# A two-layer decoder: three weight chunks of the last mixture split on ScalarE and VectorE behind the heads of the second cross attention, instead of on GpSimd beside them

## The chip, the cores and the metric

One Trainium2 chip. The same program runs on 8 cores at once, each core with its own 128 tokens in the late stages; no core waits for another. The metric is the time of the slowest core in microseconds (us). Engines are named as in the profile: PE (TensorE matmuls), PEld (TensorE weight loads), DVE (VectorE), ACT (ScalarE), POOL (GpSimd), SP (the queue that issues nearly all loads).

## The reference, cut to what matters

Two decoder layers, each with self attention, cross attention and a mixture of experts, each behind a layer norm and added to `x`. The change touches the end of layer 1: the cross attention and the mixture.

```
# cross attention (image: 257 context rows, text: 767), 16 heads of 32
img_x = attention(q, k_img, v_img)
txt_x = attention(q, k, v)              # softmax(q k / sqrt(32)) v
x = x + linear(txt_x + img_x, o_w, o_b)
# mixture: 8 experts, top 2, and a shared expert, hidden size 256
xf = layernorm(x)
scores = sigmoid(xf @ gate_w.T)
top_scores, sel_idx = top_k(scores, 2)
# for the two picked experts e (scaled by their score):
h = silu(xs @ w1[e].T) * (xs @ w3[e].T);  routed += h @ w2[e].T
shared = (silu(xf @ ws1.T) * (xf @ ws3.T)) @ ws2.T
x = x + shared + routed
```

## The kernel before

**Weights as two parts.** Matmuls run in fp32r. For accuracy each weight chunk is used as a high part (the value cast to fp32r) and a low part (the value minus the high part), and a product is three matmuls per block of 128: high by high, high by low, low by high (`product`, L447). A chunk is loaded by SP (`load_chunk`, L382) into a landing place, then "split": the high part by `split_hi` (a cast on POOL or DVE, L422) or `split_hi_act` (ACT, L429), the low part by `split_lo` (a subtraction with two SBUF inputs on POOL or DVE, L436). A chunk of the mixture named `F1h{e}` holds expert e's up weights (128x2048, 1 MB), `F1d{e}` its down weights (128x1024, 0.5 MB); e = 8 is the shared expert.

**Landing places.** `load_chunk` waits until the chunk that had the place before is split, high and low (L379, L380). F1h0, F1h2 and F1h6 land in RAW[0], F1h1, F1h3 and F1h7 in RAW[1], F1h4, F1h5 and F1h8 in VB (free once the values of the cross attention are used), the even F1d in CT, the odd in MR. So F1h3's load waits for the split of F1h1, F1h6's for that of F1h2, F1d2's for that of F1d0. SP issues in a fixed order: F1h0, F1d0, F1d1, keys of heads 8 to 11, F1h1, keys of heads 12 to 15, F1h2 (`x1_sp`); F1h3, a wait for the last attention product, F1h4, F1h5, then F1d2, F1h6, F1d3, F1h7, F1d4, F1h8 and F1d5 to F1d8 (`f1_sp`).

**The loop over 16 heads** (`x1_pe`, `x1_dve`, `x1_act`). For head h, PE computes scores into two banks (L2299), DVE takes the minimum of the image and text parts (L2424, two reductions), ACT the exponentials with their sums (L2469), DVE the reciprocal (L2431) and then scales the probabilities with two `tensor_scalar` from SBUF to SBUF (L2434), PE turns them (L464), ACT copies them out of PSUM (L2450), and PE multiplies them with the values for two heads at a time (L2323). PE may run two heads of scores ahead.

**Beside the loop** POOL splits X1o, F1h0, F1h1, F1h2 and F1d0, each as high then low (`x1_pool`).

**Behind the loop**, in each engine's order: ACT takes the high part of the attention output (L2472), then in `f1_act` splits F1h3, takes the high part of the turned layer norm (`ln_hi`, L469), splits F1d1, and goes on to the router's sigmoid. DVE takes the low part of the attention output (L2439), adds the output product to X (`add_to_x`, L540), and in `f1_dve` does the norm's statistics (L496), the normed row (L516), `split_lo` of F1h3, `ln_lo` (L474), `split_lo` of F1d1, the router. PE keeps itself busy with matmuls of zeros (`keep_warm`, L256), runs the output product (12 matmuls), turns the normed row, runs the router's product and then the products of the experts in order.

Of the kernel before, what the change touches and what calls it, by code (L numbers as in the profile page):

```python
# [107 lines left out]
def decoder(nc, a, out, counts):  # L108
    with ExitStack() as ctx:
# [115 lines left out]
        def mark(name, key, by=1):  # L225
            counts.mark(name, key, by)
            return sem(name), by

        def when(name, key):
            return sem(name), counts.value(name, key)  # L230
# [27 lines left out]
        def bank(key):  # L258
            return PS[bank_of[key]]
# [7 lines left out]
        def frees(key):  # L267
            assert key not in freed_keys, key
            freed_keys.add(key)
            return sem(f"freed{bank_of[key]}"), 1  # L270
# [65 lines left out]

        ON_POOL = ("A1o0", "A1o1", "X1o", "F1h0", "F1h1", "F1h2", "F1d0")
        ON_SCALAR = ("X1k", "X1v", "X1ki", "A1kv", "A1q0", "A1q1")  # L340

        def hi_sem(chunk):
# [82 lines left out]
        def split_hi_act(act, chunk):  # L425
            act.wait_ge(*when(raw_sem(chunk), chunk))
            if slot_free(chunk):
                act.wait_ge(*filled(slot_free(chunk)))
            act.activation(slot_view(chunk)[:, 0, 0:blocks_of(chunk)], raw_place(chunk)[1], ACT.Copy).then_inc(  # L429
                *split_mark(hi_sem(chunk), chunk, None))  # L430

        def split_lo(eng, chunk, part=None, hi_whole=False):
            n, cols = blocks_of(chunk), columns(part)
            eng.wait_ge(*when(hi_sem(chunk), chunk if part is None or hi_whole else (chunk, part)))
            dst, hi = slot_view(chunk)[:, 1, 0:n, cols], slot_view(chunk)[:, 0, 0:n, cols].bitcast(F32)
            eng.tensor_tensor(dst, raw_place(chunk)[1][:, :, cols], hi, ALU.subtract).then_inc(  # L436
                *split_mark(lo_sem(chunk), chunk, part))
# [19 lines left out]
        def grid(ps):  # L457
            return ps.rearrange("p (g n) -> p g n", g=KB)
# [65 lines left out]
        def ln_lo(v, s, t):  # L524
            turned_lo(v, (s, "T", t), XT[:, 1, :, t * P:(t + 1) * P], XT[:, 0, :, t * P:(t + 1) * P])
# [9 lines left out]
        def add_to_x(v, t, key, scale=None):  # L535
            v.wait_ge(*filled(key))
            ps = bank(key)
            v.wait_ge(*when(*x_key[t]))
            if scale is None:
                ins = v.tensor_tensor(X[:, t, :], ps, X[:, t, :], ALU.add)  # L540
            else:
                ins = v.scalar_tensor_tensor(out=X[:, t, :], in0=ps, scalar=scale, in1=X[:, t, :],
                                             op0=ALU.mult, op1=ALU.add)
            ins.then_inc(*frees(key))
            x_key[t] = (f"freed{bank_of[key]}", key)
# [1851 lines left out]
        def x1_dve(v):  # L2397
            ln_stats(v, "X1", OWN)
            for part in range(KB // 2, KB):
                split_lo(v, "X1q", part, hi_whole=True)  # L2400
            ln_xn(v, "X1", OWN, [OWN])
            v.wait_ge(*row_ready("o_b"))
            v.wait_ge(*when("xn", ("X1", OWN)))
            v.tensor_tensor(X[:, OWN, :], X[:, OWN, :], row("o_b"), ALU.add).then_inc(*mark("x_bias", 0))
            x_key[OWN] = ("x_bias", 0)
            x1_dve_values(v, QJOB - 1)
            ln_lo(v, "X1", OWN)
            x1_dve_rows(v, QJOB)
            x1_dve_normed(v, QJOB)
            x1_dve_queries(v)  # L2410
            x1_dve_values(v, TEXT_JOBS)

            v.wait_ge(*filled(("X1", "qT", 1)))
            x1_query_heads(v.tensor_copy, 1)

            for i in range(NH + 1):
                if i == 1:
                    v.wait_ge(*filled(("X1", "qT", 3)))
                    x1_query_heads(v.tensor_copy, 3)
                if i < NH:  # L2420
                    for j in range(2):
                        v.wait_ge(*filled(("X1", "s", i, j)))
                    for part, cols in PARTS:
                        ins = v.tensor_reduce(low[:, part, i:i + 1], x1_scores(i)[:, cols], AX.X, ALU.min)  # L2424
                    ins.then_inc(*mark("x1_low", i))
                if i:

                    h = i - 1
                    for j in range(2):
                        v.wait_ge(*freed(("X1", "s", h, j)))  # L2430
                    v.reciprocal(einv[:, :, h:h + 1], esum[:, :, h:h + 1]).then_inc(*mark("v_step", ("x1_inv", h)))  # L2431
                    v.wait_ge(*when("v_step", ("x1_inv", h)))
                    for part, cols in PARTS:
                        ins = v.tensor_scalar(x1_probs(h)[:, cols], x1_probs(h)[:, cols], einv[:, part, h:h + 1], None,  # L2434
                                              ALU.mult)
                    ins.then_inc(*mark("x1_probs", h))
            v.wait_ge(*when("x1_pv", NH // 2 - 1))
            v.wait_ge(*when("x1_hi", 0))
            v.tensor_tensor(XT[:, 1, :, 0:P], grid(bank(("X1", "acc"))), XT[:, 0, :, 0:P].bitcast(F32),  # L2439
                            ALU.subtract).then_inc(*frees(("X1", "acc")))  # L2440
            add_to_x(v, OWN, ("X1", "y"))

        def x1_act_turned(act, h):
# [8 lines left out]
        def x1_act(act):  # L2452
            ln_hi(act, "X1", OWN, "A1")
            x1_act_square(act, QJOB)
            x1_act_queries(act)
            for m in (0, 2):
                act.wait_ge(*filled(("X1", "qT", m)))
                x1_query_heads(act.activation, m, ACT.Copy)
            for i in range(NH + 2):
                if i >= 2:  # L2460
                    x1_act_turned(act, i - 2)
                if i < NH:
                    act.wait_ge(*when("x1_low", i))
                    if i >= 2:
                        act.wait_ge(*filled(("X1", "pT", i - 2, 1)))

                    for part, cols in reversed(PARTS):
                        act.wait_ge(*filled(("X1", "s", i, 1)))
                        act.activation(x1_probs(i)[:, cols], x1_scores(i)[:, cols], ACT.Exp, bias=low[:, part, i:i + 1],  # L2469
                                       scale=-1.0, accum_out=esum[:, part, i:i + 1]).then_inc(*frees(("X1", "s", i, part)))  # L2470
            act.wait_ge(*when("x1_pv", NH // 2 - 1))
            act.activation(XT[:, 0, :, 0:P], grid(bank(("X1", "acc"))), ACT.Copy).then_inc(*mark("x1_hi", 0))  # L2472

        def x1_pool(pool):
            ln_pool(pool, "X1", OWN)
            x1_pool_norm(pool, QJOB)
            for chunk in ("X1o", "F1h0", "F1h1", "F1h2", "F1d0"):
                split_hi(pool, chunk)
                split_lo(pool, chunk)

# [65 lines left out]
        def f1_dve(v):  # L2546
            ln_stats(v, "F1", OWN)
            ln_xn(v, "F1", OWN, [OWN])
            split_lo(v, "F1h3")
            ln_lo(v, "F1", OWN)  # L2550
            split_lo(v, "F1d1")
            router_dve(v, "F1")
            v.wait_ge(*when("scores", "F1"))
            for e in range(NE + 2):
                if e <= NE:
                    key = ("F1", "h", e)
                    v.wait_ge(*filled(key))
                    v.wait_ge(*when("silu", e))
                    if e >= 2:
                        v.wait_ge(*filled(("F1", "aT", e - 2)))  # L2560
                    v.scalar_tensor_tensor(out=PB[:, 2 + e % 2, 0:256], in0=bank(key)[:, 256:512], scalar=SCR[:, 0, e:e + 1],
                                           in1=PB[:, e % 2, 0:256], op0=ALU.mult, op1=ALU.mult).then_inc(*frees(key))
                if e:
                    key = ("F1", "aT", e - 1)
                    v.wait_ge(*when("hi", key))
                    v.wait_ge(*filled(key))
                    v.tensor_tensor(f1_rows(e - 1, 1), bank(key)[:, 0:256], f1_rows(e - 1, 0).bitcast(F32),
                                    ALU.subtract).then_inc(*frees(key))
                if e + 4 <= NE:
                    split_lo(v, f"F1h{e + 4}")  # L2570
                if 1 <= e and e + 1 <= NE:
                    split_lo(v, f"F1d{e + 1}")
            add_to_x(v, OWN, ("F1", "d"))
# [279 lines left out]
```

## Time and profile before

| | us |
|---|---|
| Median of 3 runs | 756.77 |
| The three runs | 755.13, 756.77, 792.38 |
| Profiled execution | 755.4 |
| Its span, core 2, the slowest | 753.7 |
| Spans of cores 0 to 7 | 739.3, 740.1, 753.7, 748.7, 745.5, 744.4, 734.7, 739.6 |

How to read it: the page and all answers are of core 2 unless a core is named. The span runs from the first to the last instruction. The loop over heads runs from about 629 to 696 us, the output product to 700, the mixture from there to the end. A wait in brackets behind a row is the idle time of the engine before that instruction, with what ended it.

### The profile page before, as it was taken

The page shows a single profiled execution, that of the slowest core. Times are in us where ns is not written, and L with a number is a line of the kernel's source. Part 1 is how long each engine was busy: PE and PEld are TensorE (multiplying, and loading weights), DVE is VectorE, ACT ScalarE, POOL GpSimd, SP SyncE. Part 2 cuts the span into 40 slices and gives each one's busy share as a digit, 9 for nine tenths or more (in the row PEclk, how much of TensorE's full clock was granted, in tenths as well). Part 3 has the DMA queues.
Part 4 walks back from the last instruction along what each step waited for, and adds up shares of the span by engine and source line. Part 5 has one row for each costly group of instructions (what it writes and reads, how often), then busy time and mean ns, then how long its engine had stood idle before and what let it go on. Part 6 is the DMA issues. An engine that isn't in the chain of part 4 may idle for free.

```text
span 753.7 us, 9244 instructions; the slowest of 8 cores (734.7 to 753.7 us)
## 1 busy us (share of the span) xinstructions
PE 639.4 (85%) x3161; PEld 485.0 (64%) x3161; DVE 521.7 (69%) x817; ACT 341.9 (45%) x530; POOL 197.8 (26%) x145
## 2 busy tenths in 40 slices
PE   6977989999998986889999999703947996779998
PEld 3865545778876765668888888502834474557676
DVE  6894556656369784588988988569447557885494
ACT  5022647602233342377777777411214603656473
POOL 5752204312232143000034331061036007340000
PEclk7987979999999997868888889855977998989999
DMA  6377597212041265999999614470295253830742
GB/s 201 113 218 233 153 275 226 70 64 71 1 139 44 102 188 196 290 329 308 335 301 324 232 39 148 168 258 0 70 251 181 57 112 111 210 128 1 280 138 72
DMA packets 53366, 125.02 MB, mean 166 GB/s; under 512 B 8184, under 2 KB 28184, under 8 KB 44872
## 3 DMA queue, kind: packets, MB, share of 16 engines
q1 hardware_dynamic: 46856, 103.71, 44.8%
q0 software_dynamic: 4304, 16.78, 6.6%
q10 hardware_dynamic: 2160, 3.93, 1.4%
q8 instruction: 26, 0.43, 0.2%
q14 instruction: 20, 0.16, 0.1%
HBM read 112.93 MB, written 19.66 MB: 176 GB/s over the span
## 4 chain that ended last, share of the span: by engine, by line
PE 54%; DVE 13%; issue 10%; DMA 8%; POOL 5%; ACT 5%; SPq 3%; POOLq 0%; DVEq 0%; ACTq 0%
PE PSUM L447 36%; PE PSUM L464 5%; PE PSUM L770 2%; DMA RAW<-weights_in 2%; PE PSUM L736 2%; POOL f_rows_in L1397 2%; PE PSUM L758 1%; POOL QS L1407 1%; DVE WR L422 1%; ACT WR L429 1%; DMA VB<-weights_in 1%; DMA KS<-k_hl 1%; DVE XT L474 1%; PE PSUM L950 1%; PE PSUM L2091 1%
## 5 line engine op out<-in xcount | busy, mean ns | idle before, releaser
L447 PE MATMUL PSUM<-WR,XT 128*128 128x512 f32 (+1 forms) x744 | 192.7, 416 | 6.6 <-DVE XT L474 6.0
L447 PEld LDWEIGHTS PSUM<-WR,XT 128*128 128x128 f32 x744 | 149.9, 209 | 37.4 <-issue 7.8
L464 PE MATMUL PSUM<-ident,PB 128*128 128x128 f32 x300 | 51.4, 312 | 47.6 <-DVE PB L521 26.0
L447 PE MATMUL PSUM<-WR,SRC 128*128 128x512 f32 x336 | 85.2, 408 | 4.4 <-DVE XT L474 3.5
L436 POOL TENSOR_TENSOR WR<-RAW,WR 128x2048 fp32r<-128x2048 f32 (+1 forms) x21 | 71.5, 3417 | 64.5 <-DVE WR L422 64.1
L464 PEld LDWEIGHTS PSUM<-ident,PB 128*128 128x128 f32 x300 | 40.6, 160 | 59.0 <-DVE PB L521 27.4
L447 PEld LDWEIGHTS PSUM<-WR,SRC 128*128 128x128 f32 x336 | 64.1, 195 | 18.9 <-issue 6.0
L469 ACT ACTIVATE XT<-PSUM 128x512 fp32r<-128x512 f32 x49 | 28.3, 597 | 65.7 <-PE PSUM L464 65.0
L819 DVE TENSOR_REDUCE nmx<-PSUM 128x1 f32<-128x384 f32 (+3 forms) x48 | 28.2, 598 | 30.1 <-PE PSUM L737 29.6
L447 PE MATMUL PSUM<-XT,WR 128*128 128x512 f32 x168 | 41.8, 411 | 4.8 <-issue 4.8
L447 PE MATMUL PSUM<-KS,XT 128*128 128x512 f32 x168 | 45.1, 423 | 0.0
L436 DVE TENSOR_TENSOR WR<-RAW,WR 128x2048 fp32r<-128x2048 f32 (+1 forms) x22 | 44.3, 2030 | 0.0
L530 POOL TENSOR_TENSOR rs<-rs,small 128x1 f32<-128x1 f32 x19 | 12.8, 672 | 109.2 <-DVE rs L509 94.7
L447 PEld LDWEIGHTS PSUM<-XT,WR 128*128 128x128 f32 x168 | 33.3, 200 | 12.4 <-issue 5.4
L447 PEld LDWEIGHTS PSUM<-KS,XT 128*128 128x128 f32 x168 | 34.9, 210 | 6.9
L429 ACT ACTIVATE WR<-RAW 128x2048 fp32r<-128x2048 f32 x18 | 34.3, 1907 | 7.4 <-DMA RAW<-weights_in 7.4
L474 DVE TENSOR_TENSOR XT<-PSUM,XT 128x512 fp32r<-128x512 f32 x49 | 32.4, 686 | 5.2 <-ACT XT L469 5.1
L910 ACT ACTIVATE PB<-PSUM 128x512 f32<-128x512 f32 (+2 forms) x48 | 24.5, 521 | 22.2 <-PE PSUM L759 21.9
L736 PE MATMUL PSUM<-KS,QS 128*128 128x128 f32 (+3 forms) x64 | 26.4, 465 | 7.3 <-DMA KS<-k_hl 6.5
L401 POOL DMA_INDIRECT Q<-weights_in,more_i x5 | 7.5, 1509 | 88.1 <-DVE WR L436 78.8
L2434 DVE TENSOR_SCALAR PB<-PB,einv 128x257 f32<-128x257 f32 (+1 forms) x32 | 29.8, 975 | 0.6
L256 PE MATMUL PSUM<-idle_rows 128*128 128x512 bf16 x97 | 28.3, 441 | 1.2 <-DVE idle_rows L2634 1.2
(298 smaller groups left out, 1258.3 us busy)
## 6 DMA issues: line engine op xcount, KB each, us to landing
RAW<-weights_in SPq DMA_DIRECT2D x36, 1024.0 KB, 7.4
Q<-weights_in SPq DMA_DIRECT2D x6, 1024.0 KB, 7.3
CT<-ctxT_in SPq DMA_DIRECT2D x17, 256.0 KB, 3.9
AO<-weights_in SPq DMA_DIRECT2D x4, 1024.0 KB, 7.7
ROW<-weights_in SPq DMA_DIRECT2D x4, 1024.0 KB, 8.0
f_rows_in<-idle_rows SPq DMA_DIRECT2D x2, 1920.0 KB, 10.8
QS<-f_rows_in SPq DMA_DIRECT2D x15, 256.0 KB, 8.4
f_rows_out<-PB ACTq DMA_DIRECT2D x15, 256.0 KB, 5.9
```

Of the source, the lines that this page charges most:

```text
L256: pe.matmul(PS[b], idle_rows[:, 0:P], idle_rows[:], start=True, stop=True)
L429: act.activation(slot_view(chunk)[:, 0, 0:blocks_of(chunk)], raw_place(chunk)[1], ACT.Copy).then_inc(*split_mark(hi_sem(chunk), chunk, None))
L436: eng.tensor_tensor(dst, raw_place(chunk)[1][:, :, cols], hi, ALU.subtract).then_inc(*split_mark(lo_sem(chunk), chunk, part))
L447: ins = pe.matmul(dst, lhs(l, kb), rhs(r, kb), start=first and kb == 0 and n == 0, stop=last and kb == blocks - 1 and n == 2)
L464: ins = pe.transpose(ps[:, g * P:(g + 1) * P], src[:, g * P:(g + 1) * P], ident[:])
L469: act.activation(dst, grid(bank(key)), ACT.Copy).then_inc(*mark("hi", key))
L474: v.tensor_tensor(dst, grid(bank(key)), hi.bitcast(F32), ALU.subtract).then_inc(*frees(key))
L736: pe.matmul(ps[:, first:first + n], QS[:, slot(x, jj), i * P:n], KS[:, slot(x, jj), 0:n], start=True, stop=False)
L770: ins = pe.matmul(bank(key)[64 * jj:64 * jj + 64, kt * P:S], V0[:, kt, 2 * x + jj, :], pb_slot(x, n)[:, score_cols(n, jj)], start=kt == 0, ...
L819: v.tensor_reduce(dst, src, AX.X, ALU.max).then_inc(*frees(key))
L910: act.activation(score_rows(n, pb_slot(x, n)), score_rows(n, bank(key)), ACT.Exp, scale=A0_SCALE).then_inc(*frees(key))
L2434: ins = v.tensor_scalar(x1_probs(h)[:, cols], x1_probs(h)[:, cols], einv[:, part, h:h + 1], None, ALU.mult)
```

## The change

The splits of F1h1, F1h2 and F1d0 leave POOL. Their high parts go to ACT and their low parts to DVE, placed behind the loop over heads: F1h1 before the two engines wait for the last attention product, F1h2 and F1d0's high part behind the high part of the attention output, F1h2's low part behind its low part, F1d0's low part in the mixture behind `ln_lo`. SP's order isn't changed. X1o and F1h0 stay on POOL.

```diff
-        ON_POOL = ("A1o0", "A1o1", "X1o", "F1h0", "F1h1", "F1h2", "F1d0")
+        ON_POOL = ("A1o0", "A1o1", "X1o", "F1h0")
@@ x1_dve, behind the loop
+            split_lo(v, "F1h1")
             v.wait_ge(*when("x1_pv", NH // 2 - 1))
             v.wait_ge(*when("x1_hi", 0))
             v.tensor_tensor(XT[:, 1, :, 0:P], grid(bank(("X1", "acc"))), XT[:, 0, :, 0:P].bitcast(F32),
                             ALU.subtract).then_inc(*frees(("X1", "acc")))
+            split_lo(v, "F1h2")
             add_to_x(v, OWN, ("X1", "y"))
@@ x1_act, behind the loop
+            split_hi_act(act, "F1h1")
             act.wait_ge(*when("x1_pv", NH // 2 - 1))
             act.activation(XT[:, 0, :, 0:P], grid(bank(("X1", "acc"))), ACT.Copy).then_inc(*mark("x1_hi", 0))
+            split_hi_act(act, "F1h2")
+            split_hi_act(act, "F1d0")
@@ x1_pool
-            for chunk in ("X1o", "F1h0", "F1h1", "F1h2", "F1d0"):
+            for chunk in ("X1o", "F1h0"):
                 split_hi(pool, chunk)
                 split_lo(pool, chunk)
@@ f1_dve
             ln_lo(v, "F1", OWN)
+            split_lo(v, "F1d0")
             split_lo(v, "F1d1")
```

## Rows read from the trace of the kernel before

**Rows 1.** Page, busy time, share of the span, instructions of each engine

```profile
PE 639.4 (85%) x3161; PEld 485.0 (64%) x3161; DVE 521.7 (69%) x817; ACT 341.9 (45%) x530; POOL 197.8 (26%) x145
```

**Rows 2.** DVE timeline, loop over heads: start, duration (us), line, operation

```profile
646.41 1.28 DVE L2424 TENSOR_REDUCE low<-PSUM 128x1 f32<-128x257 f32 x2
...
652.33 1.28 DVE L2424 TENSOR_REDUCE low<-PSUM 128x1 f32<-128x257 f32 x2
...
653.84 6.15 DVE L2434 TENSOR_SCALAR PB<-PB,einv 128x257 f32<-128x257 f32 x2
...
670.87 5.33 DVE L2434 TENSOR_SCALAR PB<-PB,einv 128x257 f32<-128x257 f32 x2
...
677.50 2.70 DVE L2434 TENSOR_SCALAR PB<-PB,einv 128x257 f32<-128x257 f32 x2
...
685.57 1.28 DVE L2424 TENSOR_REDUCE low<-PSUM 128x1 f32<-128x257 f32 x2
...
690.69 0.88 DVE L2434 TENSOR_SCALAR PB<-PB,einv 128x257 f32<-128x257 f32 x2
```

**Rows 3.** Timeline of POOL beside the loop, the second instruction of each split

```profile
655.07 4.51 POOL L436 TENSOR_TENSOR WR<-RAW,WR 128x2048 fp32r<-128x2048 f32 x1
...
671.27 4.51 POOL L436 TENSOR_TENSOR QS<-RAW,QS 128x2048 fp32r<-128x2048 f32 x1
...
677.17 2.35 POOL L436 TENSOR_TENSOR SRC<-CT,SRC 128x1024 fp32r<-128x1024 f32 x1
```

**Rows 4.** The same DVE timeline on core 1, reductions of heads 7 and 15

```profile
643.93 1.28 DVE L2424 TENSOR_REDUCE low<-PSUM 128x1 f32<-128x257 f32 x2
...
673.72 1.28 DVE L2424 TENSOR_REDUCE low<-PSUM 128x1 f32<-128x257 f32 x2
```

**Rows 5.** Timeline of ACT behind the loop

```profile
692.32 1.08 ACT L2450 ACTIVATE X<-PSUM 128x512 f32<-128x512 f32 x2 [0.89 <-PE PSUM L464]
695.93 0.60 ACT L2472 ACTIVATE XT<-PSUM 128x512 fp32r<-128x512 f32 x1 [2.53 <-PE PSUM L2323]
696.43 1.91 ACT L429 ACTIVATE KS<-RAW 128x2048 fp32r<-128x2048 f32 x1
```

**Rows 6.** Timeline of DVE behind the loop

```profile
696.63 0.69 DVE L2439 TENSOR_TENSOR XT<-PSUM,XT 128x512 fp32r<-128x512 f32 x1 [5.06 <-ACT XT L2472]
...
703.38 2.28 DVE L436 TENSOR_TENSOR KS<-RAW,KS 128x2048 fp32r<-128x2048 f32 x1
705.58 0.69 DVE L474 TENSOR_TENSOR XT<-PSUM,XT 128x512 fp32r<-128x512 f32 x1
706.18 1.22 DVE L436 TENSOR_TENSOR XT<-MR,XT 128x1024 fp32r<-128x1024 f32 x1
```

**Rows 7.** SP's DMA issues, and landing times of two tiles' loads

```profile
695.93 0.80 SPq L382 DMA_DIRECT2D VB<-weights_in  x2
...
697.30 1.70 SPq L382 DMA_DIRECT2D RAW<-weights_in  x1
...
DMA to landing us min/median/max: 6.8/8.1/9.4
...
DMA to landing us min/median/max: 6.0/9.9/12.0
```

**Rows 8.** Timeline of PE: after a stall, then behind the loop

```profile
660.04 1.88 PE L464 MATMUL PSUM<-ident,PB 128*128 128x128 f32 x8 [4.39 <-DVE PB L2434]
...
697.38 3.02 PE L447 MATMUL PSUM<-WR,XT 128*128 128x512 f32 x12
...
706.32 1.50 PE L447 MATMUL PSUM<-router_w,XT 128*128 128x8 f32 x12 [0.63 <-DVE XT L474]
707.68 7.31 PE L447 MATMUL PSUM<-WR,XT 128*128 128x512 f32 x24
```

**Rows 9.** Windows, core 2: busy time (x instructions) of each engine, granted clock, DMA

```profile
659.00:665.00 6.00, 4.96 (x44) 4.19 (x46) 5.22 (x11) 2.53 (x6) 0.57 (x1) 0.72 1.02 330
...
706.00:712.00 6.00, 5.68 (x24) 4.79 (x25) 2.63 (x12) 1.29 (x2) 0.00 (x0) 0.72 0.92 323
```

## The prediction

> **What bounds the kernel now.** I read the page first: PE is busy for 85% of the span [rows 1]. So a step off PE is worth only what PE waits for it. Then I read the DVE timeline of the loop over heads. Scaling one head's probabilities (two instructions of L2434) takes 0.88 us, but three times in the second half of the loop it takes 6.15, 5.33 and 2.70 us [rows 2]. The reader is to see that the data are the same size each time. The timeline of POOL for the same stretch says what is special: the three long ones lie on the splits of F1h1, F1h2 and F1d0, and each ends 0.4 to 0.7 us behind the end of a POOL subtraction: 659.99 against 659.58, 676.20 against 675.78, 680.20 against 679.52 [rows 2, 3]. DVE is locked out until POOL is done. PE's timeline shows who pays: before its transposes at 660.04 it stood for 4.39 us, released by L2434 [rows 8]. So the stalls lie on PE's path.
>
> **What the change removes: 9.6 us.** Undisturbed, two heads take 5.92 us (the reductions at 646.41 and 652.33) [rows 2]. The eight heads from the one at 652.33 to the one at 685.57 took 33.24 us; at the undisturbed pace they take 4 x 5.92 = 23.68. Gain 9.56. It includes the slow clock that follows each stall. Upper bound: the sum of the excess on DVE, 5.27 + 4.45 + 1.82 = 11.5 us, if all of it came back and the pace were a little better besides. Lower bound: core 1 had the same eight heads in 673.72 - 643.93 = 29.79 us, so a gain of 6.1 [rows 4]; there the stalls fell where PE had other work. I take core 2's own 9.6, as it is the slowest core, by 753.7 - 748.7 = 5 us.
>
> **What it adds.** (a) ACT: F1h1's high part. ACT finishes with the last head at 692.32 + 1.08 = 693.40 and idles for 2.53 us before the attention output at 695.93; a 2048-column cast takes 1.91 [rows 5]. It fits, ending at about 695.2. Cost 0; without that cover it would be 1.9.
>
> (b) DVE: F1h1's low part, 2.28 us (as F1h3's) [rows 6]. DVE is idle from 690.69 + 0.88 = 691.57 [rows 2], but the instruction waits for ACT's cast, so it runs from 695.3 to 697.55. The low part of the attention output stands behind it in order and before began at 696.63 [rows 6]. It is late by 0.9 us, and PE's output product with it. Cost 0.9, bounds 0 (were ACT's cast done in time) and 2.3 (the whole subtraction).
>
> (c) ACT: F1h2's and F1d0's high parts, 1.9 and, at half the columns, about 1 us. They end near 699.4. ACT's next need is F1h3, see (d). Cost 0. DVE: F1h2's low part, 2.28 us, from 698.2 to 700.5; the output product takes 3.02 us [rows 8], so `add_to_x` is wanted at 701.4 only. Cost 0.
>
> (d) The wait that is easy to miss. F1h3 lands where F1h1 landed, and its load waits until F1h1's low part is done. Before that was at 659.6 [rows 3], and F1h3 had long landed when ACT split it at 696.43 without a wait [rows 5]. Now the load can't be issued before 697.6. Who waits: ACT's split of F1h3 stands ahead of `ln_hi`, and DVE's split of it ahead of `ln_lo`, so the whole mixture, router included, stands behind a load. Call its landing time L. The load is issued at 697.65 and lands at 697.65 + L; ACT's cast ends 1.96 later (0.05 to start, 1.91), DVE's subtraction 2.33 after that (0.05 and 2.28), and `ln_lo` starts 0.08 before its forerunner's end, as in the rows. That is 701.86 + L. It was 705.58 [rows 6]. The delay is L - 3.7. Three 1 MB loads now leave together: F1h3, then F1h4 and F1h5. The nearest rows are the loads into VB: F1h4 and F1h5 went out together at 695.93, F1h8 later, and they landed after 6.8 us at least, 8.1 in the median and 9.4 at most. RAW's loads took 6.0 at least and 12.0 at most; the 12.0 is the one at 697.30, with 2.5 MB issued just ahead of it [rows 7]. First of a burst is what F1h3 is, so L = 6.8 and the delay is 3.1 us, which contains the 0.9 of (b). Bounds: L = 6.0 gives 2.3; L = 9.4 gives 5.7.
>
> The Trainium skill, "DMA: Bandwidth & Descriptors", section "Queues, rings and completion order", says that the descriptors of one hardware queue are consumed in ring order on each DMA engine. By that F1h3 isn't slowed by F1h4 and F1h5 behind it, and the sum is as above; were they to share evenly, L would be that of rival 2.
>
> (e) The clock. Before, PE's last filler ended at 705.7 and the router started 0.63 us later [rows 8]. Now the filler ends 0.9 later, at 706.6, and the router starts 3.1 later, at 709.4: PE stands for 2.8 us. After the 4.39 us gap the granted clock was 0.72 of full over 6 us, a loss of 6 x 0.28 = 1.7 us; but it was 0.72 over the 6 us from 706 too [rows 9], and the first two expert products took 7.31 us against 2 x 3.02 [rows 8], so 1.3 us is paid already. The longer gap adds between nothing (the same loss in the same place) and 1.7 (both); it is shorter than the gap of the row, so I take less than the middle, 0.7. The dearest end is both products wholly at the lower level, 1.2 GHz: 4 x 3.02 = 12.1 us, or 4.8 more.
>
> (f) DVE: F1d0's low part, 1.22 us (as F1d1's) [rows 6], now ahead of the router's steps on DVE. The router's product takes PE 1.50 us and the first expert's about 3.5 more [rows 8], and only when that is full are the scores wanted; two small splits (2.4 us) and the router's short steps fit into those 5 us. Cost 0. SP: F1d2's load, which went behind F1h5, now waits for this split and goes at about 711, with F1h6 behind it. PE wants F1d2 only behind five expert products and two down products: 707.7 + 7.3 + 3 x 3.0 + 2 x 1.5 = 727 before, 731 now. Even the slowest landing, 12.0, puts it at 723, which leaves 8 us for its two splits of about 1 us each. F1h6 is wanted some 9 us later still. Cost 0. F1d3 and F1h7 waited for the low parts of F1d1 and F1h3 before as well, and move with them.
>
> **The sum.** -9.6 + 3.1 + 0.7 = -5.8 us. The profiled execution would be 755.4 - 5.8 = 749.6. The median of the runs is 1.4 above that execution, so 756.8 - 5.8 = **751.0 us**.
>
> **The rivals.**
> 1. Less comes back: the new slowest core gains like core 1, 6.1 us. For it: the cores' stalls fell at different heads. Against: core 2 leads by 5 us and its gain is read directly. -6.1 + 3.8 = -2.3: 754.5.
> 2. **Slower: the late load of F1h3.** The three loads share the DMA engines evenly. 3.5 MB took from 695.93 to 697.30 + 12.0 = 709.3 [rows 7], so 3 MB take 11.5 us; L = 11.5 gives 7.8, and PE, cold after 7 us, pays up to the 4.8 of (e). -9.6 + 7.8 + 4.8 = +3.0: 759.8. It decides from L = 3.7 + 9.6 - 4.8 = 8.5 with the dear clock, from 12.6 with the cheap one. For it: landings up to 12.0 [rows 7]. Against: those stood behind others.
> 3. The late load costs nothing: with L at 4.6 or less only (b)'s 0.9 stays (no new gap, so no clock). -9.6 + 0.9 = -8.7: 748.1. Against: no 1 MB load in these rows landed under 6.0.
> 4. The change doesn't do what it says: DVE is stalled by its own memory traffic, not by POOL, and the loop keeps its pace. +3.8: 760.6. Against: the coincidence in rows 2 and 3. The Trainium skill, "SBUF — State Buffer", section "Who interferes with whom", speaks of a port pair that VectorE and GpSimd hold in turn for a whole instruction; the 5 us stalls agree, since they outlast one POOL instruction of 4.51.
>
> **How the numbers follow.** Forecast 0.62 (its own range 748.5 to 753.5, from L and the clock), rival 1 0.14, rival 2 0.10, rival 3 0.07, rival 4 0.05, others 0.02. The range 746.5 to 757.5 takes in the forecast, rivals 1 and 3 and a gain of 11.5; rivals 2 and 4 stay outside. About 2%, 15 us, is what a measurement of this kernel can tell from no change. Faster by more needs more than all DVE stalls, slower by more more than all bounds together: 0.03 each, 0.94 within.
>
> **What would show it.** Right: no L2434 pair over 1 us after head 2; eight heads in about 24 us; DVE's low part of the attention output behind a 2.28 us subtraction; SP issuing F1h3 within 0.3 us of it; ACT idle some 5 us until RAW lands, then L469; a hole in PE of about 3 us ahead of the router, then a clock under 1. Wrong: stalls of L2434 without POOL beside them; F1h3 landing later than F1h4 or after 9 us; PE waiting for F1h6, F1h7 or F1d2 in the mixture; another wait in place of L2434 in the loop.

## The result, and the profile after

| | us | ratio to before, 95% interval |
|---|---|---|
| Before, median of 20 runs | 753.37 | |
| After, median of 20 runs | 745.49 | 0.9897 [0.9873, 0.992] |
| Predicted | 751.0 (746.5 to 757.5) | |

The change makes the kernel faster by 1.0%, 7.9 us between the medians. The predicted gain was 5.8 us. The absolute time falls 1.0 us below the low end of the range. (The median of before, 756.77 from 3 runs at the time of the prediction, is 753.37 over 20.) Here and below the medians take in every run, while a ratio and its interval leave out the runs in which some cores showed a lower granted clock and a longer time.

The page of the kernel after, first and busy lines. Its slowest core is core 7, before it was core 2:

```profile
span 744.0 us, 9244 instructions; the slowest of 8 cores (732.2 to 744.0 us)
...
PE 617.9 (83%) x3161; PEld 462.4 (62%) x3161; DVE 516.3 (69%) x820; ACT 344.9 (46%) x533; POOL 182.8 (25%) x139
```

POOL's busy time is 15 us under that of [rows 1], by the six instructions that left it; PE stays the busiest engine.

The DVE timeline of core 7, the loop over heads and behind it (columns as in [rows 2]; L2440 is the low part of the attention output, L2439 before):

```profile
646.85 1.28 DVE L2424 TENSOR_REDUCE low<-PSUM 128x1 f32<-128x257 f32 x2
...
648.37 0.88 DVE L2434 TENSOR_SCALAR PB<-PB,einv 128x257 f32<-128x257 f32 x2
...
670.54 1.28 DVE L2424 TENSOR_REDUCE low<-PSUM 128x1 f32<-128x257 f32 x2
...
680.21 2.29 DVE L436 TENSOR_TENSOR WR<-RAW,WR 128x2048 fp32r<-128x2048 f32 x1 [3.66 <-ACT WR L429]
682.42 0.69 DVE L2440 TENSOR_TENSOR XT<-PSUM,XT 128x512 fp32r<-128x512 f32 x1
683.34 2.29 DVE L436 TENSOR_TENSOR QS<-RAW,QS 128x2048 fp32r<-128x2048 f32 x1 [0.23 <-ACT QS L429]
686.22 0.69 DVE L540 TENSOR_TENSOR X<-PSUM,X 128x512 f32<-128x512 f32 x1 [0.58 <-PE PSUM L447]
...
692.89 2.29 DVE L436 TENSOR_TENSOR KS<-RAW,KS 128x2048 fp32r<-128x2048 f32 x1 [3.63 <-ACT KS L429]
695.10 0.68 DVE L474 TENSOR_TENSOR XT<-PSUM,XT 128x512 fp32r<-128x512 f32 x1
```

The eight heads from the reduction at 646.85 to the one at 670.54 take 23.69 us, where [rows 2] has 33.24, and a pair of L2434 takes 0.88. Behind the loop stand the new subtractions: F1h1's at 680.21, which waited 3.66 us for ACT, F1h2's at 683.34. Then comes the wait that matters: F1h3's subtraction at 692.89 stood 3.63 us for ACT's cast, and `ln_lo` (695.10) is behind it. The same stretch on ACT:

```profile
678.27 1.91 ACT L429 ACTIVATE WR<-RAW 128x2048 fp32r<-128x2048 f32 x1
680.91 0.60 ACT L2475 ACTIVATE XT<-PSUM 128x512 fp32r<-128x512 f32 x1 [0.73 <-PE PSUM L2323]
681.40 1.90 ACT L429 ACTIVATE QS<-RAW 128x2048 fp32r<-128x2048 f32 x1
683.21 1.05 ACT L429 ACTIVATE SRC<-CT 128x1024 fp32r<-128x1024 f32 x1
690.94 1.91 ACT L429 ACTIVATE KS<-RAW 128x2048 fp32r<-128x2048 f32 x1 [6.69 <-DMA RAW<-weights_in]
692.76 0.58 ACT L469 ACTIVATE XT<-PSUM 128x512 fp32r<-128x512 f32 x1
```

F1h1's cast (678.27) ends at 680.18, inside the idle time before the last attention product; F1h2 and F1d0 follow the high part of the output. Then ACT idles 6.69 us for a DMA. In [rows 5] F1h3's cast came without a wait. The chain of waits names the DMA (start, us, what):

```profile
680.21 2.30 DVE WR L436
...
682.53 0.02 SPq L380
...
682.58 8.34 DMA RAW<-weights_in
...
690.94 1.92 ACT KS L429
```

F1h1's subtraction ends, SP is released, F1h3's load takes 8.34 us, ACT casts. SP's rows show the same wait as one long entry, F1h2's issue at 648.15 and F1h3's at the end of it:

```profile
648.15 34.78 SPq L382 DMA_DIRECT2D RAW<-weights_in  x2
682.98 1.99 SPq L382 DMA_DIRECT2D VB<-weights_in  x2
```

PE, and the windows over the same time (columns as in [rows 9]):

```profile
683.16 3.02 PE L447 MATMUL PSUM<-WR,XT 128*128 128x512 f32 x12 [0.68 <-DVE XT L2440]
...
695.83 2.72 PE L447 MATMUL PSUM<-router_w,XT 128*128 128x8 f32 x12 [4.36 <-DVE XT L474]
698.42 7.12 PE L447 MATMUL PSUM<-WR,XT 128*128 128x512 f32 x24
```

```profile
692.00:698.00 6.00, 2.17 (x11) 2.17 (x11) 5.11 (x4) 3.57 (x4) 0.00 (x0) 0.72 0.30 128
698.00:704.00 6.00, 6.00 (x21) 4.94 (x22) 1.28 (x11) 1.28 (x2) 0.00 (x0) 0.71 0.91 282
```

Two narrower windows, over the hole and over the router's product alone:

```profile
692.80:695.80 3.00, 0.00 (x0) 0.00 (x0) 2.91 (x3) 2.77 (x4) 0.00 (x0) 0.81 0.33 139
695.80:698.50 2.70, 2.67 (x13) 2.67 (x13) 2.25 (x2) 0.00 (x0) 0.00 (x0) 0.50 0.08 9
```

PE stands 4.36 us before the router, the router's product takes 2.72 us, where [rows 8] has 1.50, at a granted clock of 0.50, that is 1.2 GHz. The clock fell while PE stood still: its mean over the last 3 us of the hole, with no matmul in them, is 0.81. It is 0.72 and 0.71 over the two windows of 6 us. Core 2 of the same execution looks otherwise, ACT first, then PE:

```profile
684.78 1.91 ACT L429 ACTIVATE KS<-RAW 128x2048 fp32r<-128x2048 f32 x1 [3.07 <-DMA RAW<-weights_in]
```

```profile
689.67 1.50 PE L447 MATMUL PSUM<-router_w,XT 128*128 128x8 f32 x12 [0.74 <-DVE XT L474]
```

There the load landed 4.8 us behind F1h1's subtraction, and PE stood 0.74 us. So the price of the late load isn't one number; it differs between cores.

**A table by stage** takes the other cores in. All are starts in the DVE timelines: the reductions of heads 0, 7 and 15, the low part of the attention output, `add_to_x`, `ln_lo` and the last `add_to_x`; means over the eight cores of one profiled execution. The sum runs to the end of the last `add_to_x`, 0.7 us more than the six stages.

| us | heads 0 to 7 | 7 to 15 | to low part | to add | to ln_lo | to last add | sum |
|---|---|---|---|---|---|---|---|
| before | 22.6 | 32.8 | 11.1 | 3.8 | 5.15 | 43.9 | 120.0 |
| after | 22.6 | 23.7 | 11.9 | 3.8 | 6.28 | 44.0 | 112.9 |

Gain 9.1, given back 0.8 + 1.1 + 0.1: 7.1 us. From add to `ln_lo`, five cores took 5.26 to 5.51 and cores 3, 4 and 7 took 7.06, 7.26 and 8.88; the same three took 45.8 us for the last stage, the others 42.7 to 43.5.

### The profile page after: what moved, and what is told of

Read it like the earlier page. It is cut to its first block, busy times and chain, and to the rows that moved or that the text cites. A ratio compares the mean times of both kernels' runs of the same rounds, so it can differ in the third digit from the quotient of the medians.

```text
span 744.0 us, 9244 instructions; the slowest of 8 cores (732.2 to 744.0 us)
## 1 busy us (share of the span) xinstructions
PE 617.9 (83%) x3161; PEld 462.4 (62%) x3161; DVE 516.3 (69%) x820; ACT 344.9 (46%) x533; POOL 182.8 (25%) x139
## 3 DMA queue, kind: packets, MB, share of 16 engines
q10 hardware_dynamic: 2160, 3.93, 1.4%
## 4 chain that ended last, share of the span: by engine, by line
PE 42%; DVE 19%; DMA 17%; issue 11%; ACT 5%; POOL 2%; SPq 2%; DVEq 0%; ACTq 0%; POOLq 0%
PE PSUM L447 24%; DMA RAW<-weights_in 6%; DVE WR L436 4%; PE PSUM L464 3%; PE PSUM L770 2%; DMA RAW<-weights_in,more_i 2%; DVE XT L474 2%; PE PSUM L736 2%; POOL f_rows_in L1397 2%; PE PSUM L2323 2%; DMA Q<-weights_in,more_i 2%; DMA ROW<-weights_in,more_i 2%; DMA KS<-k_hl 2%; DMA QS<-MR 1%; PE PSUM L758 1%
## 5 line engine op out<-in xcount | busy, mean ns | idle before, releaser
L447 PE MATMUL PSUM<-WR,XT 128*128 128x512 f32 (+1 forms) x744 | 179.1, 393 | 9.6 <-DVE XT L474 7.8
L447 PEld LDWEIGHTS PSUM<-WR,XT 128*128 128x128 f32 x744 | 137.2, 192 | 40.4 <-issue 11.1
L464 PE MATMUL PSUM<-ident,PB 128*128 128x128 f32 x300 | 47.8, 296 | 43.3 <-DVE PB L521 28.6
L436 POOL TENSOR_TENSOR WR<-RAW,WR 128x2048 fp32r<-128x2048 f32 (+1 forms) x20 | 67.2, 3373 | 63.2 <-DVE WR L422 62.9
L464 PEld LDWEIGHTS PSUM<-ident,PB 128*128 128x128 f32 x300 | 37.8, 151 | 53.6 <-DVE PB L521 30.1
L436 DVE TENSOR_TENSOR WR<-RAW,WR 128x2048 fp32r<-128x2048 f32 (+1 forms) x23 | 46.5, 2041 | 3.7 <-ACT WR L429 3.7
L819 DVE TENSOR_REDUCE nmx<-PSUM 128x1 f32<-128x384 f32 (+3 forms) x48 | 28.2, 598 | 29.5 <-PE PSUM L737 29.0
L447 PE MATMUL PSUM<-KS,XT 128*128 128x512 f32 x168 | 41.1, 393 | 2.7 <-DVE XT L474 2.7
L447 PEld LDWEIGHTS PSUM<-KS,XT 128*128 128x128 f32 x168 | 30.9, 188 | 10.2 <-issue 3.9
L910 ACT ACTIVATE PB<-PSUM 128x512 f32<-128x512 f32 (+2 forms) x48 | 24.5, 522 | 23.7 <-PE PSUM L759 23.4
L736 PEld LDWEIGHTS PSUM<-KS,QS 128*128 128x128 f32 x64 | 15.3, 241 | 21.6 <-issue 13.0
L758 PE MATMUL PSUM<-QS,KS 128*128 128x512 f32 (+3 forms) x64 | 24.6, 423 | 4.0 <-DMA QS<-MR 4.0
## 6 DMA issues: line engine op xcount, KB each, us to landing
ROW<-weights_in SPq DMA_DIRECT2D x4, 1024.0 KB, 10.3
```

The source lines that it names most:

```text
L447: ins = pe.matmul(dst, lhs(l, kb), rhs(r, kb), start=first and kb == 0 and n == 0, stop=last and kb == blocks - 1 and n == 2)
L464: ins = pe.transpose(ps[:, g * P:(g + 1) * P], src[:, g * P:(g + 1) * P], ident[:])
L736: pe.matmul(ps[:, first:first + n], QS[:, slot(x, jj), i * P:n], KS[:, slot(x, jj), 0:n], start=True, stop=False)
L758: pe.matmul(ps[:, cols], KS[:, slot(x, jj), k], QS[:, slot(x, jj), q], start=True, stop=False)
L819: v.tensor_reduce(dst, src, AX.X, ALU.max).then_inc(*frees(key))
L910: act.activation(score_rows(n, pb_slot(x, n)), score_rows(n, bank(key)), ACT.Exp, scale=A0_SCALE).then_inc(*frees(key))
```

## The experiments

The first stage's start differs by up to 19 us between cores and moves from run to run, in code that no kernel here changes, and the metric takes the slowest core. So small differences between variants are read from three things: the ratio of the runs, the mean over all cores and runs against before on the same chip, and the sum of the stages as in the table above. All are given here together:

| kernel | median, us | ratio to before | mean core, us | sum of stages |
|---|---|---|---|---|
| before (in the batches of runs) | 752.2 to 754.7 | 1 | 0 | 120.0 |
| changed kernel, again | 749.44 | 0.992 [0.9888, 0.9952] | -5.3 | 113.2 |
| F1h1 back on POOL | 749.93 | 0.9922 [0.9895, 0.9949] | -3.9 | 115.0 |
| F1h3 in its own buffer | 747.77 | 0.9928 [0.9898, 0.9959] | -8.2 | 111.5 |
| F1h4, F1h5 after F1h3 landed | 747.96 | 0.9923 [0.9889, 0.9958] | -7.0 | 112.3 |
| own buffer, F1h1's low part later | 744.9 | 0.9896 [0.9862, 0.9929] | -8.0 | 111.7 |
| F1h4, F1h5 ahead of F1h3 | 752.44 | 0.9985 [0.9948, 1.0022] | -1.2 | 119.3 |
| the same with fillers | 749.66 | 0.9953 [0.9919, 0.9988] | -3.5 | 117.5 |
| own buffer, F1h1's cast on POOL | 742.2 | 0.9877 [0.9849, 0.9904] | -8.7 | 110.2 |
| all four chunks behind the loop | 736.49 | 0.9797 [0.9754, 0.984] | -14.5 | 106.1 |
| the same, again | 738.79 | 0.9832 [0.9804, 0.986] | -14.2 | 106.0 |
| the same, F1h6 and F1h7 issued earlier | 737.71 | 0.9814 [0.9789, 0.984] | -14.4 | 104.7 |

### Again, and one part undone

The changed kernel unchanged:

> The changed kernel once more, as the base for the other three. Theory (the loop over heads gains about 9 us because POOL no longer locks DVE out; F1h3's load, now issued only behind F1h1's split, holds up the mixture where it lands late): ratio to before 0.99. In the profile the eight heads from the reduction of head 7 to that of head 15 take 23.7 us on every core, and the time from add_to_x (L540) to ln_lo (L474), 5.15 us before, is 5.2 on cores where the 1 MB load lands in under 5 us and 7 to 9 where it takes 6 to 8. Rival (the late load is hidden, the rest is noise between cores): that time is 5.2 on all cores in another profile.

The loop took 23.7 us on all cores. From add to `ln_lo`, four cores took 5.3 to 5.4 and four 6.6 to 7.9. Which cores are late isn't fixed: cores 1, 3, 4 and 7 here, 3, 4 and 7 in the first profile. The rival falls.

```diff
-        ON_POOL = ("A1o0", "A1o1", "X1o", "F1h0")
+        ON_POOL = ("A1o0", "A1o1", "X1o", "F1h0", "F1h1")
-            split_lo(v, "F1h1")
-            split_hi_act(act, "F1h1")
-            for chunk in ("X1o", "F1h0"):
+            for chunk in ("X1o", "F1h0", "F1h1"):
```

> One part undone: F1h1 is split on POOL in the loop again, F1h2 and F1d0 stay behind it. Theory: one stall comes back (L2434 at 6 us once, loop longer by 4 to 5 us), but F1h3's load goes early again, so L540 to ln_lo is 5.15 on all cores, the low part of the attention output isn't 0.8 late and no hole opens in PE ahead of the router. Sum 4 to 5 minus 0.8 minus 1.1 minus about 0.5 of clock: 2 to 3 us slower than the changed kernel, ratio to before 0.993 to 0.995. Rival (late load costs nothing): 3.5 to 4.5 us slower than the changed kernel, 0.995 to 0.996. Second rival (moving F1h1 doesn't pay, since its price behind the loop equals its stall): same time as the changed kernel.

Heads 7 to 15 took 28.2 us in the mean, so F1h1's stall is worth 4.5; by core it is 1.8 to 7.3. On cores 0 and 7, where only the subtraction fell on a scaling (the pair of L2434 took 4.31 us), it is 1.8. On core 5, the dearest, both POOL instructions did, DVE and then POOL:

```profile
646.17 6.85 DVE L2434 TENSOR_SCALAR PB<-PB,einv 128x257 f32<-128x257 f32 x2
```

```profile
646.14 1.89 POOL L422 CAST WR<-RAW 128x2048 fp32r<-128x2048 f32 x1 [16.96 <-DMA RAW<-weights_in]
648.11 4.50 POOL L436 TENSOR_TENSOR WR<-RAW,WR 128x2048 fp32r<-128x2048 f32 x1
```

The low part (11.07), the add to `ln_lo` (5.15 on all cores) and the last stage (43.7) went back as expected. The sum of stages is 2.0 us over the changed kernel's mean of 113.0, and the mean core 1.4 us slower. The ratios don't tell the two apart, and 0.9922 misses the 0.993 to 0.995 expected. So by the stages F1h1's move pays about 2 us, not its whole stall, because of what it sets off; the runs alone don't show it.

### The wait alone taken away

```diff
-        F1_RAW = [0, 1, 0, 1, 2, 3, 0, 1, 2]
+        F1_RAW = [0, 1, 0, "q", 2, 3, 0, 1, 2]
+            if place == "q":
+                return place, land(2), None
```

> The suspected wait alone is taken away: F1h3 lands in a buffer of its own (Q1, unused since the self attention), so its load waits for no split; the rest is the changed kernel. Theory: L540 to ln_lo back at 5.15 us on every core, no hole in PE ahead of the router, the low part of the attention output still 0.8 late. Mean over cores 1.2 to 2 us better than the changed kernel, the slowest cores by up to 5; ratio to before 0.986 to 0.988. Rival (the late load is hidden): same time as the changed kernel within 0.5 us.

From add to `ln_lo` all eight cores took 5.15 us, and PE's hole before the router was that of before on all of them (core 0):

```profile
683.02 1.50 PE L449 MATMUL PSUM<-router_w,XT 128*128 128x8 f32 x12 [0.63 <-DVE XT L476]
```

The sum of stages is 1.5 us under the changed kernel's, the mean core 2.9 us. The ratio of the slowest cores, 0.9928, missed the 0.986 to 0.988 expected and doesn't resolve it. In the profile core 7 took 48.0 us for the last stage, where the others took 42.7 to 44.2: its load of F1h8 took 9.6 us to land, ACT waited 2.58 us for it, PE stood 1.64 us, and its next two products took 2.23 and 3.93 us, where those around them took 1.6 and 2.9, at a granted clock of 0.75 and 0.72. Why that load was late isn't shown.

### What stretches the landing

```diff
             load_chunk(sp, "F1h3")
+            sp.wait_ge(*when(raw_sem("F1h3"), "F1h3"))
```

> SP issues F1h4 and F1h5 only when F1h3 has landed; nothing else differs from the changed kernel. If F1h3's landing time is stretched by the two loads behind it on the same queue, it lands in under 5 us on all cores and the time from L540 to ln_lo is 5.2 to 5.3 everywhere: 1 to 1.5 us better in the mean than the changed kernel. If it is stretched by other cores' traffic, some cores still show 6 to 8 us and the time is that of the changed kernel. F1h4 is wanted some 14 us after F1h3's landing, so the later issue itself costs nothing.

The landing times, from F1h1's subtraction to ACT's cast: 4.8 to 8.4 us in the first profile, 4.9 to 7.5 in the second, 4.9 to 6.4 here; means 5.8, 6.0 and 5.5. The sum of stages is 0.7 us under the changed kernel's, where 1 to 1.5 was expected if the loads behind F1h3 were to blame. They explain the longest landings at most. Four cores still took 5.6 to 6.4 with F1h3 alone, so something else stretches it. Traffic of other cores is the obvious suspect; no run here shows it.

### F1h3 last of three, and the clock

```diff
-            load_chunk(sp, "F1h3")
-            for chunk in ("F1h4", "F1h5"):
+            for chunk in ("F1h4", "F1h5", "F1h3"):
```

> The changed kernel with SP's order turned: F1h4 and F1h5 go out ahead of F1h3, so F1h3 lands last of three. Theory (the mixture stands behind F1h3's landing): it lands some 21.8 us behind the last reduction, by the rate of the burst before (3.5 MB in 13.4 us), so ln_lo starts 26 us behind it where it was 20.0 before and 22 with the change: 4 us more in the mean, and 1 to 2 more for the clock after a hole of 5 to 6 us in PE. Ratio to before 0.997 to 1.000. Rival (the order on one queue doesn't matter, the three share evenly): same time as the changed kernel within 0.5 us.

F1h3 landed 8.7 to 11.1 us behind F1h1's subtraction, 9.9 in the mean. From add to `ln_lo`: 10.3 us in the mean, 9.1 to 11.5, so 4 us more than the changed kernel, as expected, and the last stage took 46.2 in place of 44.0. The ratio is back at 0.9985. Core 1's ACT and PE:

```profile
694.97 1.91 ACT L429 ACTIVATE KS<-RAW 128x2048 fp32r<-128x2048 f32 x1 [9.29 <-DMA RAW<-weights_in]
```

```profile
699.86 2.72 PE L447 MATMUL PSUM<-router_w,XT 128*128 128x8 f32 x12 [6.93 <-DVE XT L474]
```

The mixture does stand behind this one load, and SP's order decides when it lands. The Trainium skill, "DMA: Bandwidth & Descriptors", section "Queues, rings and completion order", says that the descriptors of one queue are consumed in ring order on each DMA engine; these rows agree, since F1h3's landing moved with its place.

```diff
-            keep_warm(pe, T_RING, 7)
+            keep_warm(pe, T_RING, 29)
             ln_ready(pe, "F1", OWN)
```

> The same with 22 more filler matmuls (5 us) ahead of the router, so that PE has nearly no hole before it. Theory: the clock after the hole costs 1 to 2 us, and the router and the first two expert products get them back: 1 to 2 us better than the same kernel without them, the time from ln_lo to the last add back at 42.7 to 44.3 us. Rival (the clock falls there anyway, as it did before with a hole of 0.6 us): no difference.

With the same load as late (10.4 us from add to `ln_lo`) the last stage took 44.4 us in place of 46.2: the clock after the hole was worth 1.8 us. The two ratios' intervals overlap; the mean core is 2.3 us better. Core 2, whose hole was filled up to 0.35 us:

```profile
697.74 1.50 PE L447 MATMUL PSUM<-router_w,XT 128*128 128x8 f32 x12 [0.35 <-DVE XT L474]
```

### What exactly locks DVE out

On top of the kernel with F1h3 in its own buffer:

```diff
+            if chunk in ON_POOL or chunk == "F1h1":
+                return "w_hi_p"
-            split_hi_act(act, "F1h1")
+            split_hi(pool, "F1h1")
```

> F1h3 in a buffer of its own (Q1); F1h1's high part, one cast of 1.9 us, is made by POOL in the loop again, its low part on DVE behind the loop. Theory (DVE's scaling waits for the one POOL instruction that runs, not for a split as a whole): at most one L2434 instruction of the pair grows, by no more than the cast's 1.9 us, the eight heads from 7 to 15 take 23.7 to 25.5 us, and the subtraction of 2.28 us behind the loop needn't wait for ACT, so the low part of the attention output is on time (11.07). The time from the reduction of head 0 to the last add is within 1 us of the kernel with F1h3 in Q1 (111.5). Rival (any POOL work beside the loop sets off the long stall): the loop grows by 4 us or more.

Heads 7 to 15 took 23.68 to 23.74 us on all cores. On core 4 the cast fell right on a scaling, POOL and DVE:

```profile
657.29 1.89 POOL L424 CAST WR<-RAW 128x2048 fp32r<-128x2048 f32 x1 [17.04 <-DMA RAW<-weights_in]
```

```profile
657.26 2.60 DVE L2436 TENSOR_SCALAR PB<-PB,einv 128x257 f32<-128x257 f32 x2
```

The pair took 2.60 us in place of 0.88, and heads 7 to 15 still took 23.74. In the undisturbed loop DVE is idle for 1.04 us in every second head, which takes up part of the delay, and the three reductions behind this one stood 0.6, 0.3 and 0.1 us late. So a delay of 1.7 us is regained within three heads. The sum of stages, 110.2, is the best of those that move three chunks; 0.8 us of that is the low part of the output, on time at 11.07. Core 2's longest stall in the kernel before shows the same step by step, first POOL's cast ahead of the subtraction of [rows 3], then the instruction view of DVE (min/median/max ns, then starts):

```profile
653.10 1.89 POOL L422 CAST WR<-RAW 128x2048 fp32r<-128x2048 f32 x1 [16.11 <-DMA RAW<-weights_in]
```

```profile
L2434 DVE TENSOR_SCALAR PB<-PB,einv x2: 1297/3114/4930, 653.8 to 655.1; 128x257 f32<-128x257 f32 x1, 128x767 f32<-128x767 f32 x1
```

The small scaling took 1297 ns from 653.84 and ended 0.15 us behind POOL's cast; the large one took 4930 ns and ended 0.4 us behind POOL's subtraction [rows 3]. Each waits for the one POOL instruction that runs.

### A version that beats both

```diff
-        ON_POOL = ("A1o0", "A1o1", "X1o", "F1h0")
+        ON_POOL = ("A1o0", "A1o1", "X1o")
-        F1_RAW = [0, 1, 0, 1, 2, 3, 0, 1, 2]
+        F1_RAW = [0, 1, "q", "a", 2, 3, 0, 1, 2]
```

F1h2 lands in Q1, F1h3 in AO. DVE's order behind the loop is low part of the output, F1h0, add, norm, F1h1, `ln_lo`, F1h2, router, F1h3, F1d0, F1d1; ACT's is F1h0, high part of the output, F1h1, F1h2, F1d0, F1h3, `ln_hi`.

> A version meant to beat both: F1h0's split leaves POOL too, F1h2 lands in Q1 and F1h3 in AO (both unused by then), so that no load waits for a split behind the loop; ACT and DVE split all four up chunks and F1d0 behind the loop, with F1h0's low part behind the low part of the attention output. Theory: the stall of 5.07 us at head 0 goes as well, heads 0 to 7 take 1.8 + 3 x 5.92 = 19.6 in place of 22.6 us; heads 7 to 15 take 23.7; the low part of the attention output is on time (11.1 from the last reduction, not 11.9); L540 to ln_lo 5.15. From the reduction of head 0 to the last add: 120.0 before, 113 with the change, 108 here. Ratio to before 0.982 to 0.986. Rival (DVE behind the loop becomes the bound, with 2 x 2.28 us more to do there): the same gain in the loop is given back ahead of the first expert's scaling, and the time equals that of the changed kernel.

The DVE timeline of core 7:

```profile
624.68 1.29 DVE L2426 TENSOR_REDUCE low<-PSUM 128x1 f32<-128x257 f32 x2 [1.37 <-PE PSUM L2301]
...
627.87 0.88 DVE L2436 TENSOR_SCALAR PB<-PB,einv 128x257 f32<-128x257 f32 x2
...
638.70 1.29 DVE L2426 TENSOR_REDUCE low<-PSUM 128x1 f32<-128x257 f32 x2 [1.04 <-PE PSUM L2301]
...
641.18 1.28 DVE L2426 TENSOR_REDUCE low<-PSUM 128x1 f32<-128x257 f32 x2
...
675.92 0.69 DVE L2441 TENSOR_TENSOR XT<-PSUM,XT 128x512 fp32r<-128x512 f32 x1 [5.06 <-ACT XT L2476]
676.52 2.28 DVE L438 TENSOR_TENSOR WR<-RAW,WR 128x2048 fp32r<-128x2048 f32 x1
679.72 0.69 DVE L542 TENSOR_TENSOR X<-PSUM,X 128x512 f32<-128x512 f32 x1 [0.91 <-PE PSUM L449]
...
684.88 0.68 DVE L476 TENSOR_TENSOR XT<-PSUM,XT 128x512 fp32r<-128x512 f32 x1
```

No stall at head 0: heads 0 to 7 took 16.5 us, where I had expected 19.6, since I took the steady pace for the first heads, which run at 2.2 us each before the value products begin. Behind the loop nothing is late. It is 2.0% and 1.7% faster than before in the two batches, and 7 us better than the changed kernel in the sum of stages. The last stage grew by 1.3 us, to 45.2; core 2's ACT shows a reason:

```profile
699.25 1.92 ACT L431 ACTIVATE QS<-RAW 128x2048 fp32r<-128x2048 f32 x1 [2.33 <-DMA RAW<-weights_in]
```

> The version with all of F1h0 to F1h3 split behind the loop, once more, as a base for the other order of loads and to narrow its interval: ratio to before 0.976 to 0.984, the reduction of head 0 to the last add 106 us in the mean over cores, heads 0 to 7 in 16.5 us.

The second batch gave the same stages (16.5, 23.7, 11.07, 5.15, 45.1).

```diff
-            for chunk in ("F1h4", "F1h5"):
+            for chunk in ("F1h4", "F1h5", "F1h6"):
-                if e + 4 <= NE:
-                    load_chunk(sp, f"F1h{e + 4}")
+                if e + 5 <= NE:
+                    load_chunk(sp, f"F1h{e + 5}")
```

> The version with all of F1h0 to F1h3 split behind the loop, and F1h6 and F1h7 each issued one step earlier in SP's order, ahead of F1d2 and F1d3. Theory: in that version ACT waited up to 2.3 us for F1h6 in the mixture, since its load stood on SP behind F1d2, which waits for F1d0's split, while its own landing place was free 10 us before. Without that, the time from ln_lo to the last add falls from 45.2 to about 44 in the mean, and the ratio to before from 0.980 to 0.978. Rival (the rings are full anyway): F1d2 and F1d3 then come later, and the time is the same.

The last stage fell to 43.7 us and ACT's wait moved to the F1d chunks; the ratio, 0.9814 where 0.978 was expected, can't be told from 0.9832 in the same batch.

The last variant has F1h1's low part behind the output's low part, in the kernel with F1h3 in its own buffer:

```diff
-            split_lo(v, "F1h1")
             v.wait_ge(*when("x1_pv", NH // 2 - 1))
...
+            split_lo(v, "F1h1")
             split_lo(v, "F1h2")
```

> F1h3 lands in a buffer of its own, and F1h1's low part on DVE stands behind the low part of the attention output, not ahead of it. Theory: the 0.8 us by which that low part was late (11.88 us from the last reduction, 11.07 before) comes back, all of it: the two subtractions of 2.28 us fit behind it, but add_to_x may start late, since 2 x 2.28 is more than the 3.02 us of the output product: 11.07 plus up to 1.5 us more at add_to_x. So either 0.8 us better than with F1h1 ahead, or up to 0.7 worse; worked out: low part 0.69, then 4.5 us of splits, against 3.8 from low part to add, so 1.4 late, and 0.6 us worse in the sum.

The low part came at 11.07, the add 5.00 us behind it in place of 3.8: 0.8 won, 1.2 lost, close to what was worked out (0.8 and 1.4).

## Why the prediction was right or wrong

The sign, the mechanism of the gain and the wait for F1h3 were right. What failed is the size of terms: the landing time "L = 6.8" in (d), with it the 0.7 of (e), and the base in "756.8 - 5.8". The gain between the medians came out 2.1 us larger than forecast and the base 3.4 us lower, and together they took the absolute time out of the range.

- **Gain of the loop, 9.6.** Right: 9.1 in the mean over cores, 6.1 to 12.3 by core, 9.6 for a core like core 2. The granted clock over these heads rose from 0.90 (core 2 before) to 1.00 (core 7 after), so the slow clock behind the stalls went with them. Head pairs at 5.92 us, no stall after head 2. One part undone gives 4.5 us of it back for F1h1.
- **(a), (c), (f): cost 0.** Right: the cast of F1h1 fits ACT's idle time, F1h2's subtraction ends before the add is wanted (to add 3.80 as before), and neither F1d2 nor F1h6 is late for PE.
- **(b) 0.9.** Right: 0.8.
- **(d) Wrong in size.** The step "First of a burst is what F1h3 is, so L = 6.8 and the delay is 3.1 us". The delay, L - 3.7, held; on core 7, 8.34 - 3.7 = 4.6 against 0.82 + 3.73 in the stages. But L was 4.8 to 5.1 on five of the eight cores and 6.6 to 8.4 on three, 5.8 in the mean. Low part and `ln_lo` together cost 1.9 us, not 3.1. The lower bound of 6.0 was itself too high, because the rows were read on core 2 alone. It is F1h0's load, which also goes first of a burst. On the other cores of the same trace that load took 4.8, 5.0, 6.3, 4.8, 4.8, 5.0 and 5.1 us, so a landing near 5 us was there to be read. Core 0 and core 2:

```profile
DMA to landing us min/median/max: 4.8/4.8/4.8
```

```profile
DMA to landing us min/median/max: 6.0/6.0/6.0
```

- **(e) 0.7 for the clock.** Right that a long hole costs; too much for the mean. The late cores paid about 2.9 us (45.8 against 42.9), and 2.0 in the second profile, but the cores with a hole under 1 us took 0.9 us less than the cores of before, so the mean moved by 0.1. The rows show where: "1.3 us is paid already" was read on core 2, and it held for five cores of before, whose first two expert products took 7.3 us at a granted clock of 0.72. On the other three they took 5.7 at 1.00, behind the same hole of 0.63 us. Core 4 of before:

```profile
700.09 1.50 PE L447 MATMUL PSUM<-router_w,XT 128*128 128x8 f32 x12 [0.63 <-DVE XT L474]
701.45 5.72 PE L447 MATMUL PSUM<-WR,XT 128*128 128x512 f32 x24
```

On the five early cores of the changed kernel they took 5.7 everywhere. What decides between the two isn't shown.

- **The sum.** -9.6 + 3.1 + 0.7 = -5.8; the stages give -9.1 + 1.9 + 0.1 = -7.1, and the runs -7.9 in the first batch and about -6.0 (0.992 of 754.7) in the second. Of the 2.1 us by which the first batch beat the forecast, the stages show 1.3; the other 0.8 isn't shown. What is left of the 5.5 us between 751.0 and 745.5 is the base: "756.8 - 5.8" stood on a median of 3 runs that was 3.4 us high. The base needed a spread of its own in the range: 756.77 was the higher of two close runs, 755.13 and 756.77, and the third took 792.38.
- **Rivals.** 1: not seen; the slowest core after, core 7, gained 9.9 in the loop, and no core less than core 1's 6.1. 2: the trio doesn't share evenly, and turning its order shows what that case would have cost. 3 came near on five cores: L was 4.8 to 5.1, not under 4.6, and `ln_lo` was late by 0.1 to 0.4 us beyond the 0.8 of (b). What stood against it, no 1 MB load under 6.0, was true of core 2 alone. 4 fell: the loop ran free once POOL's work was gone.

## What to carry to other kernels

When work leaves an engine to end a stall, follow its buffers too: the split that moved behind the loop took the next load's landing place with it, and the whole last stage waited for a load that had been free. Spare landing places for two loads, and then the same move for the chunk left in the loop, doubled the gain. A landing time has to be read on every core of the trace, not on the slowest alone. And a prediction of an absolute time needs the base's own spread in its range.

## What the runs showed that I had not expected

- Which POOL instruction stands beside DVE decides: a cast of 1.9 us alone costs the loop nothing, while a cast and a subtraction of 4.5 us cost 1.8 to 7.3 us, 4.5 in the mean, by where they fall. DVE waits for the one instruction that runs, and the loop regains a delay of 1.7 us within three heads.
- The same 1 MB load, from the same place in SP's order, took 4.8 to 8.4 us from core to core in one execution. The Trainium skill, "DMA: Bandwidth & Descriptors", section "Anatomy of one DMA — SWDGE (gpsimd) path", gives a fit of 2.0 us plus the bytes at 436 GB/s, an estimate of 4.4 us for 1 MB; that is for another way of issue, and the quickest cores here come within 0.4 us of it.
- The router's product of 12 small matmuls took 1.50 us behind a hole of up to 1 us, and 2.72 behind holes from 3.4 to 7.0 us, 1.8 times as long, at a granted clock of 0.50. Behind holes from 1.5 to 3.2 us it took anything from 1.50 to 2.47 from core to core.
